# SiLU in place of tanh in the shared experts, four plain slot loads, the softplus series on ScalarE, and residual rows by transposing matmuls

### What is the reference?

```python
def _bi_wkv(r, k, v, w, u, time_emb):      # scans in both directions over t
    ...
    base = sigmoid(r) * (num / maximum(den, 1e-08))
    return base * (0.8 + 0.2 * tf)

def _L0_attn_ref(x, W_in, b_in, W_gate, b_gate, forget_lambda):
    alpha = exp(-8 * softplus(forget_lambda) * sigmoid(recurrence_gate))
    beta = sqrt(1.0 - alpha ** 2 + 1e-06)
    return _linear_scan(alpha, beta * sigmoid(input_gate) * x)

def _L0_ffn_ref(x, ...):
    ...                                     # top 2 of 8 by sigmoid(logits), normalized
    out = einsum('te,teh->th', comb, expert_out)     # silu(gate) * up, then down
    sgate = silu(einsum('th,jih->tji', xt, sg))
    sup = einsum('th,jih->tji', xt, su)
    return out + einsum('tji,jhi->th', sgate * sup, sd)

x = x + attn(wkv(x, f))
x = x + ffn(wkv(x, f))
```

### What does the change do?

The shared experts' activation is one Silu on ScalarE and one multiplication on VectorE, in place of a tanh and two VectorE instructions; the identity that adds the residual's rows is no longer doubled, and the base rows no longer halved. Those rows are put into PSUM by matmuls with `is_transpose=True`. Silu and exp are in different table sets, so the order of ScalarE's and VectorE's work in a batch is another, with other table loads, and six chunks instead of five stand ahead of the projection. The softplus series moves from GpSimd to ScalarE. Four visits instead of two have their rows loaded plainly; the third and fourth are turned by TensorE into a PSUM bank of their own and copied out by ScalarE.

```diff
@@ -52,14 +52,17 @@
 NXK = 3
+NXS = 4
 LAST = NTILES - 1
...
 W1 = CC * SEG + 1
-BEFORE_PROJECT = 5
+BEFORE_PROJECT = 6
 NPAR = 7 * CC
...
 ROW = C + 4
+NCOL = 88
+ODD = (15, 13, 11, 9, 7, 5, 3, 1)
 LIM = 30.0
...
@@ -287,14 +291,14 @@
                     ("sc", 2), ("lt", 2), ("ls", 2), ("ls2", 2), ("lp", 2), ("la", 2), ("lq", 2), ("lm", 2),
-                    ("ct", 4), ("ctt", 4), ("df", 4), ("os", 4), ("dec", 16), ("eps", 1), ("one", 1)):
+                    ("ct", 4), ("ctt", 4), ("df", 4), ("os", 4), ("dec", 16), ("eps", 1), ("one", 1), ("cf", 8)):
         col[name] = (at, n)
...
             COL_IN = dict(col)
-    assert at <= 84
+    assert at <= NCOL
     COND = PARIN[:, NPAR:].rearrange("p (b t) -> p b t", b=B)
@@ -349,6 +353,7 @@
     psGU = [flat[:, 0:3 * 512], flat[:, 3 * 512:6 * 512]]
+    psX = flat[:, 6 * 512:6 * 512 + C]
     psA = [flat[:, 6 * 512:6 * 512 + NLA * P], flat[:, 7 * 512:7 * 512 + I - NLA * P]]
@@ -409,17 +414,15 @@
-        for t in range(2):
+        for t in range(NXS):
             sp.dma_start(XS[:, t, :], tiles[:, ORDER[t], :]).then_inc(s_xs[t], 16)
-        for t in range(2, 2 + NXK):
-            load_slots(t)
-            if t == 2:
-                sp.wait_ge(s_base, B)
-                sp.dma_start(out_v[:, B - 1, :, :], BASE[:, :, :]).then_inc(s_out_stored, 16)
-        for t in range(2 + NXK, NTILES):
-            sp.wait_ge(s_xkt_done, t - NXK - 1)
-            sp.wait_ge(s_w_done, t - NXK + 1)
-            sp.wait_ge(s_ti_done, t - NXK + 1)
+        sp.wait_ge(s_base, B)
+        sp.dma_start(out_v[:, B - 1, :, :], BASE[:, :, :]).then_inc(s_out_stored, 16)
+        for t in range(NXS, NTILES):
+            if t >= NXS + NXK:
+                sp.wait_ge(s_xkt_done, t - NXS - NXK + 1)
+                sp.wait_ge(s_w_done, t - NXK + 1)
+                sp.wait_ge(s_ti_done, t - NXK + 1)
             load_slots(t)
@@ -428,15 +431,17 @@
         g.memset(ZROW[:, :], 0.0).then_inc(s_consts, 1)
-        g.memset(IDENT2[:, :], 0.0).then_inc(s_consts, 1)
+        g.memset(IDENTX[:, :], 0.0).then_inc(s_consts, 1)
         pool.wait_ge(s_consts, 4)
...
                         pattern=[[-1, P]], channel_multiplier=1).then_inc(s_ident_ok, 1)
-        g.affine_select(out=IDENT2[:, :], in_=IDENT2[:, :], compare_op=ALU.not_equal, fill=2.0, base=0,
+        g.affine_select(out=IDENTX[:, :], in_=IDENTX[:, :], compare_op=ALU.not_equal, fill=1.0, base=0,
                         pattern=[[-1, P]], channel_multiplier=1).then_inc(s_ident_ok, 1)
...
                         pattern=[[1, P]], channel_multiplier=-1).then_inc(s_tri0, 1)
+        for i, k in enumerate(ODD):
+            g.memset(par("cf", i, 1), 1.0 / k).then_inc(s_coef, 1)
         exact = dict(allow_small_or_imprecise_dtypes=True)
@@ -456,24 +461,8 @@
         pool.wait_ge(s_par3, 3)
-        g.tensor_tensor(par("ls2"), par("ls"), par("ls"), ALU.mult).then_inc(s_par3, 1)
-        pool.wait_ge(s_par3, 4)
-        g.tensor_scalar(par("lp"), par("ls2"), 1.0 / 17, 1.0 / 15, ALU.mult, ALU.add).then_inc(s_par3, 1)
-        step = 5
-        for k in (13, 11, 9, 7, 5, 3, 1):
-            pool.wait_ge(s_par3, step)
-            g.tensor_tensor(par("lp"), par("lp"), par("ls2"), ALU.mult).then_inc(s_par3, 1)
-            pool.wait_ge(s_par3, step + 1)
-            g.tensor_scalar(par("lp"), par("lp"), 1.0 / k, None, ALU.add).then_inc(s_par3, 1)
-            step += 2
-        pool.wait_ge(s_par3, step)
-        g.tensor_tensor(par("lp"), par("lp"), par("ls"), ALU.mult).then_inc(s_par3, 1)
-        pool.wait_ge(s_par3, step + 1)
-        g.tensor_scalar(par("lp"), par("lp"), -8.0, None, ALU.mult).then_inc(s_par3, 1)
-        g.tensor_scalar(par("lm"), par("lam"), 0.0, -4.0, ALU.max, ALU.mult).then_inc(s_par3, 1)
-        pool.wait_ge(s_par3, step + 3)
-        g.tensor_tensor(par("sc"), par("lp"), par("lm"), ALU.add).then_inc(s_sc_ok, 1)
-
+        g.tensor_tensor(par("ls2"), par("ls"), par("ls"), ALU.mult).then_inc(s_ls_ok, 1)
+        g.tensor_scalar(par("lm"), par("lam"), 0.0, -4.0, ALU.max, ALU.mult).then_inc(s_ls_ok, 1)
@@ -507,7 +496,8 @@
         pool.wait_ge(s_down_done, B)
-        pool.wait_ge(s_xk[2], 16 * CC * NQ)
+        for i in range(NXS):
+            pool.wait_ge(s_xs[i], 16)
         for m in range(2):
@@ -582,6 +572,25 @@
+        def softplus_scale():
+            act.wait_ge(s_ls_ok, 2)
+            act.wait_ge(s_coef, len(ODD))
+            for i in range(len(ODD)):
+                if i:
+                    act.wait_ge(s_series, CC * i)
+                for cc in range(CC):
+                    a.activation(par("lp", cc, 1), par("lp" if i else "ls2", cc, 1), ACT.Identity,
+                                 scale=par("ls2", cc, 1) if i else 1.0 / 17,
+                                 bias=par("cf", i, 1)).then_inc(s_series, 1)
+            act.wait_ge(s_series, CC * len(ODD))
+            for cc in range(CC):
+                a.activation(par("lp", cc, 1), par("lp", cc, 1), ACT.Identity,
+                             scale=par("ls", cc, 1)).then_inc(s_series, 1)
+            act.wait_ge(s_series, CC * (len(ODD) + 1))
+            for cc in range(CC):
+                a.activation(par("sc", cc, 1), par("lp", cc, 1), ACT.Identity, scale=-8.0,
+                             bias=par("lm", cc, 1)).then_inc(s_sc_ok, 1)
+
         def recurrence_gate(n, n1):
@@ -630,14 +639,13 @@
             act.wait_ge(s_out_stored, 16 * m1)
-            a.activation(BASE[:, :, :].rearrange("p t c -> p (t c)"), psB, ACT.Copy,
-                         scale=0.5).then_inc(s_base, 1)
-
-        def tanh_gate(m, c):
+            a.activation(BASE[:, :, :].rearrange("p t c -> p (t c)"), psB, ACT.Copy).then_inc(s_base, 1)
+
+        def gate_silu(m, c):
             act.wait_ge(s_gu_done, m * (NSH * IC) + (c + 1))
             if c >= 2:
-                act.wait_ge(s_tgg_done, m * (NSH * IC) + (c - 1))
-            a.activation(TG[:, c % 2, :], PS[:, c % 4, 0:T], ACT.Tanh, scale=0.5).then_inc(s_tg_done, 1)
+                act.wait_ge(s_act_done, m * (NSH * IC) + (c - 1))
+            a.activation(TG[:, c % 2, :], PS[:, c % 4, 0:T], ACT.Silu).then_inc(s_tg_done, 1)
@@ -660,10 +668,11 @@
         exp_ln_set()
+        softplus_scale()
         invert(0, 1, 0)
         exp_tanh_set()
-        act.wait_ge(s_sc_ok, 1)
         recurrence_gate(0, 1)
+        act.wait_ge(s_sc_ok, CC)
         alpha(0, 1)
@@ -679,45 +688,50 @@
         def batch(n, n1, m, last):
-            n2 = None if last else act.snap(n + 2)
-            decays(n, n1, 1)
+            act.wait_ge(s_z1, n)
+            exp_uk(n, n1, 1)
+            silu_tanh_set()
+            gate_silu(m, 0)
+            tanh_x(n, n1)
+            gate_silu(m, 1)
             rows(m, n)
-            exp_uk(n, n1, 1)
-            tanh_gate(m, 0)
-            tanh_x(n, n1)
-            tanh_gate(m, 1)
             exp_ln_set()
             invert(n, n1, 0)
-            exp_tanh_set()
-            tanh_gate(m, 2)
+            silu_tanh_set()
+            gate_silu(m, 2)
+            decays(n, n1, 1)
+            gate_silu(m, 3)
+            gate_silu(m, 4)
+            gate_silu(m, 5)
             recurrence_gate(n, n1)
+            exp_ln_set()
             alpha(n, n1)
-            tanh_gate(m, 3)
             alpha_square(n, n1)
-            tanh_gate(m, 4)
+            silu_tanh_set()
+            gate_silu(m, 6)
             input_gate(n, n1)
-            tanh_gate(m, 5)
-            if not last:
-                decays(n1, n2, 0)
+            gate_silu(m, 7)
             one_minus(n, n1)
-            tanh_gate(m, 6)
+            gate_silu(m, 8)
             sqrt_set()
             beta(n, n1)
-            exp_tanh_set()
-            tanh_gate(m, 7)
             exp_ln_set()
             invert(n, n1, 1)
-            exp_tanh_set()
-            tanh_gate(m, 8)
+            silu_tanh_set()
+            gate_silu(m, 9)
             tanh_x1(n, n1)
-            tanh_gate(m, 9)
+            exp_ln_set()
             if last:
...
                 a.activation(SC[:, :, :], LG[:, :, :], ACT.Exp).then_inc(s_r_e, 1)
+                silu_tanh_set()
+                base_rows(m, n)
             else:
+                n2 = act.snap(n + 2)
                 keys(n1, n2)
+                decays(n1, n2, 0)
+                base_rows(m, n)
                 exp_uk(n1, n2, 0)
-            base_rows(m, n)
@@ -725,9 +739,13 @@
         for c in range(NSH * IC):
-            tanh_gate(B - 1, c)
-        silu_tanh_set()
-
+            gate_silu(B - 1, c)
+
+
+        def slot_x(t, p):
+            act.wait_ge(s_xt_done, t + 1)
+            act.wait_ge(s_up_done, t - 1)
+            a.copy(XST[:, p, :, :].rearrange("p c n -> p (c n)"), psX).then_inc(s_xst_done, 1)
@@ -751,6 +769,8 @@
             shift(t - 1, (t - 1) % 2)
+            if t + 1 < NXS:
+                slot_x(t + 1, (t + 1) % 2)
             silu(t, t % 2)
@@ -890,21 +910,11 @@
-        def shared_mul(m, c):
-
+        def shared_act(m, c):
```

(83 more changed lines are left out.)

### What did one profiled run look like?

How to read it: one execution, slowest core, us unless ns; L and a number is a source line. 1 busy time by engine, 2 the same in 40 slices (tenths; PEclk the granted TensorE clock), 3 DMA queues, 4 the chain that set the end, 5 groups by cost and what they waited for, 6 DMA issues and landing times.

```text
span 322.4 us, 4485 instructions
## 1 busy us (share of the span) xinstructions
PE 277.5 (86%) x1201; PEld 200.8 (62%) x1201; DVE 231.5 (72%) x583; ACT 175.4 (54%) x387; POOL 76.8 (24%) x88
## 2 busy tenths in 40 slices
PE   0371977999899989999999869999999999999970
PEld 0250856889788978888885535655656556666650
DVE  5996899998999989968450645677667775677520
ACT  6439755957596558721301544556654665556610
POOL 6871000000000000004770203132413313323311
PEclk9995899999999999999999998999999999999995
DMA  7999970000000100599523863476754343343121
GB/s 238 437 362 366 426 329 0 0 0 33 0 0 0 35 1 0 200 379 379 205 100 90 301 229 40 51 227 97 226 103 56 42 52 41 49 56 37 16 33 16
DMA packets 35732, 42.33 MB, mean 131 GB/s; under 512 B 24704, under 2 KB 32896, under 8 KB 33920
## 3 DMA queue, kind: packets, MB, share of 16 engines
q1 hardware_dynamic: 30768, 28.81, 27.8%
q0 software_dynamic: 4800, 13.14, 16.6%
q10 hardware_dynamic: 144, 0.14, 0.3%
HBM read 32.96 MB, written 9.12 MB: 130 GB/s over the span
## 4 chain that ended last, share of the span: by engine, by line
PE 49%; DVE 12%; ACT 10%; POOL 10%; issue 8%; DMA 7%; SPq 3%; DVEq 0%; ACTq 0%; POOLq 0%
PE ps L1368 28%; PE ps L1369 8%; PE ps L1282 5%; POOL slots L490 5%; PE ps L1293 4%; DMA sb_slot_blocks<-slots 4%; PE ps L1244 2%; SPq L408 2%; POOL sb_params L467 2%; ACT L545 2%; POOL sb_params L465 1%; DVE sb_weights L858 1%; DMA out<-sb_weighted,sb_slot_token_idx 1%; DMA sb_weights<-fT 1%; ACT sb_z_first L583 1%
## 5 line engine op out<-in xcount | busy, mean ns | idle before, releaser
L744 ACT COPY sb_shared_act<-sb_w_in 32x160 f32<-32x160 f32 x190 | 61.2, 322 | 43.1 <-DVE sb_w_in L1202 41.2
L1368 PE MATMUL ps<-sb_weights,sb_slot_x_t 128*128 x192 | 72.7, 529 | 3.2 <-DVE sb_weighted L1215 3.1
L1282 PE MATMUL ps<-sb_x_t,sb_weights 128*128 128x256 f32 x320 | 71.7, 381 | 0.9 <-DVE sb_shared_act L902 0.9
L1282 PEld LDWEIGHTS ps<-sb_x_t,sb_weights 128*128 128x128 f32 x320 | 59.9, 190 | 11.0 <-DVE sb_shared_act L902 3.2
L505 POOL DMA_INDIRECT out<-sb_weighted,sb_slot_token_idx x24 | 37.4, 1556 | 93.6 <-DMA out<-sb_weighted,sb_slot_token_idx 50.3
L1368 PEld LDWEIGHTS ps<-sb_weights,sb_slot_x_t 128*128 128x128 f32 x192 | 36.6, 193 | 36.8 <-issue 35.2
L1195 DVE TENSOR_TENSOR sb_shared_act<-sb_shared_act,ps 128x640 f32<-128x640 f32 x20 | 16.4, 821 | 42.7 <-PE ps L1368 33.5
L490 POOL DMA_INDIRECT slots<-sb_x_rows,sb_slot_idx x16 | 15.7, 984 | 126.1 <-DVE sb_slot_idx L1112 121.6
L1368 PE MATMUL ps<-sb_weights,sb_shared_act 128*128 x160 | 38.3, 387 | 1.5 <-ACT sb_shared_act L744 1.0
L1293 PE MATMUL ps<-sb_weights,sb_shared_act 128*128 128x256 f32 x160 | 36.2, 381 | 0.7 <-DVE sb_shared_act L902 0.7
L1368 PEld LDWEIGHTS ps<-sb_weights,sb_shared_act 128*128 128x128 f32 x160 | 30.4, 193 | 7.7 <-issue 3.6
(11 more groups left out here) (185 smaller groups left out, 370.3 us busy)
## 6 DMA issues: line engine op xcount, KB each, us to landing
sb_weights<-wall SPq DMA_DIRECT2D x10, 1920.0 KB, 14.7
slots<-sb_zero_row SPq DMA_DIRECT2D x1, 2600.0 KB, 24.1
sb_slot_blocks<-slots SPq DMA_DIRECT2D x144, 16.0 KB
out<-sb_base_rows SPq DMA_DIRECT2D x4, 256.0 KB, 3.0
sb_weights<-fT SPq DMA_DIRECT2D x1, 768.0 KB, 5.5
sb_weights<-xT SPq DMA_DIRECT2D x1, 768.0 KB, 7.0
out<-sb_weighted,sb_slot_token_idx POOLq DMA_INDIRECT x24, 3.8
sb_slot_meta<-slots SPq DMA_DIRECT2D x18, 2.0 KB, 2.1
```

The source lines that it names most:

```text
L744: last = a.copy(dst, src)
L1282: last = mm(PS[:, c % 4, g * T:(g + 1) * T], WE[:, E + j, a0:a0 + P], X2T[:, hc, :], start=(hc == 0), stop=(hc == CC - 1))
L1368: return mm(out_cols, lhsT, wflat[:, bass.ds(e * WCOLS + a0, n)], start=start, stop=stop)
```

### How fast was the old version?

| what | value |
|---|---|
| median of three runs | 325.12 us (324.88 to 326.26) |
| the profiled execution | 324.5 us, its span 322.4 us |
| TensorE busy | 277.5 us, 86% |
| VectorE busy | 231.5 us, 72% |
| ScalarE busy | 175.4 us, 54% |
| GpSimd busy | 76.8 us, 24% |
| mean granted TensorE clock | 0.967 |

### What was predicted before the run?

Time was placed at the start (ScalarE waiting for GpSimd), the batch loop (TensorE nearly never idle, chain through DVE and ScalarE) and the expert stage's block load. 2.2 + 3.0 + 1.4 + 4.3 = 10.9 us, so 314.4 us, range 310.5 to 319.5.

### Faster or slower?

Run time went down by 2.6%.

The kernel went from 325.07 us to 317.04 us (315.84 to 317.51), a ratio of 0.974 with a 95% interval of 0.971 to 0.977: 8.0 us less, where the prediction's sum was 10.9. The profiled execution's span went from 322.4 to 314.6 us, 7.8 us less.

A forecast was written before the change was run, and what follows sets the result against it.

The forecast's parts named there:

- The start: First gate, waiting for GpSimd's series: twenty ScalarE instructions, 3.5 to 4 us, fit 4.29 us of idle; 2.2 us saved.
- The batches: Batch loop and what follows its last projection: 3.0 us saved in the loop, some 1.4 us behind it.
- the loop: From one projection to the next: 34 us a batch goes to 33.0 us, 1.0 us a batch, 3.0 in all.
- behind the last projection: Ahead of the router: one chunk less stands there, which with the residual saves some 1.4 us.
- VectorE's saved instructions: Batch loop: VectorE loses ten 0.41 us instructions, three or four of them ahead of the projection.
- the share of the residual by transposing matmuls: Residual in the batch loop: one-pass transposes save 0.5 us, putting TensorE's floor at about 31.9 us a batch.
- The new table loads: ScalarE in the loop: three to four more loads of 1.28 us, two between recurrence gate and input gate.
- The visits: Entry of the expert stage: plain loads remove the block-load stall, 3.1 us on TensorE plus about 1.2 us of clock.
- Its clock part: Entry of the expert stage: about 1.2 us for the 8 us slice in which the granted clock was 0.8.
- The rival that the time goes up: Loop's three table loads a batch fully on the chain, 11.5 us; expert stage awaits second weights: about 330 us; slower 0.05.

### Why was the prediction right in the whole, and wrong at the start?

**The main cause of the 8.0 us** is two gains: 4.7 us in the batches, through VectorE's ten instructions less a batch together with the sixth chunk ahead of the projection, and 4.5 us in the visits up to the first mixed one, through the plain loads. Putting a second VectorE instruction back for each chunk cost 5.2 us (322.47 us to 317.25); going back to two plain loads brought 3.7 us of the 4.5 back at that place and cost 2.3 us in all (319.53 us). Against them stands a loss at the start, the series on ScalarE: with the series alone put back on GpSimd the kernel took 314.56 us, 2.5 to 2.7 us less.

**The start: wrong, and the one step that failed outright.** The prediction took the first gate's wait of 5.41 us for GpSimd's series as 2.2 us to be gained, and sized twenty small ScalarE instructions at 3.5 to 4 us, which would fit an idle time of 4.29 us. They took 6.4 us (10.71 to 17.10). At 0.19 to 0.21 us each, as the tiny ScalarE instructions with constant scale and bias take in the kernel before, twenty make some 4 us; those of the series take scale and bias from memory, a column per partition, nearly all of them both. The changed kernel's trace, all sixteen of that line (min/median/max, ns):

```profile
L582 ACT ACTIVATE sb_params<-sb_params x16: 279/372/388, 10.7 to 15.7; 128x1 f32<-128x1 f32 x16
```

The Trainium skill, page "ScalarE: Activation LUTs", section "What ACT_TABLE_LOAD costs", gives 186 ns for constants and some 93 ns more for each such column operand. The trace agrees: the median of 372 ns is 186 + 2 x 93. Since each step of the polynomial needs the one before, a pair of instructions took 0.67 us (5.37 us for eight pairs). The excess over the idle time pushed the first inverse from 14.74 to 17.01, and with it the projection that the gate waits for (18.54 to 20.53), so the wait for the scale was traded for a later input: what was left of the gain was 0.1 us at VectorE's next input (28.84 to 28.71). Then a VectorE instruction of 0.69 us took 1.46 us (L896, issued at 28.71), because it now fell together with GpSimd's 1.47 us addition (28.16 to 29.63), whose input from VectorE had also come 2.2 us later. These 0.77 us turned the small gain into the loss of 0.6 us. They repeat: in a second profiled execution of the changed kernel the same instruction took 1.46 us against GpSimd's from 28.96 to 30.42, and with the series on GpSimd, where the two do not meet, it takes 0.69 us. By the Trainium skill, page "SBUF — State Buffer", section "Who interferes with whom", the two engines share a port pair as an exclusive lock, and a VectorE instruction with two inputs in SBUF, as this one is, contends with a GpSimd instruction that reads SBUF. The trace agrees that they contend; L896 ends 0.54 us after GpSimd's, which is less than its own 0.69 us, so that it was kept out until GpSimd's end is not shown.

The start came out 0.6 us longer instead of 2.2 us shorter, 2.8 us apart; that is nearly all of the miss, since the prediction's sum was 10.9 us and 8.0 us were measured, and the smaller errors elsewhere nearly cancel. (10.9 us off 325.1 are 314.2 us, not the 314.4 that it gives.) Part of the 0.6 us is not the series': counted from ScalarE's last tanh ahead of it (8.54, 8.79 and, in the second execution, 9.59), the first transposes came after 25.9 us before and 26.3 us in both executions after, so the series and what it pushed lost 0.4 us. With the series on GpSimd and the wait for the scale moved behind the gate they came after 25.0 us, and by the clock of the trace 0.7 us earlier than before the change; that much of the 2.2 us was there.

**The batches: the sum right, its parts only in part.** Forecast were 3.0 us in the loop and 1.4 us behind the last projection, 4.4 us; measured were 3.2 and 1.5 us, 4.7 in all. From one projection to the next it was to be 33.0 us and was 33.15 and 32.32 us (34.09 and 33.95 before); the first batch, up to its projection, gained 0.6 us (15.66 to 15.06). Right was that VectorE's saved instructions count because the chain passes VectorE ahead of the projection. Wrong was the share of the residual by transposing matmuls: 0.5 us a batch was taken off TensorE's work, but in the later batches TensorE waited for VectorE at the next projection anyway, and with ordinary matmuls the time was the same, 317.23 us; only in the first batch, where it did not wait, they may have counted. The new table loads, eleven more of 1.28 us (36 after, 25 before), were no trouble where the prediction feared them: from the recurrence gate to the end of the second inverse one batch took 12.20 us before (86.23 to 98.43) and 12.12 us after (85.33 to 97.45). Two of the eleven were not in the source at all. The trace shows them in the middle of L555, at the loop's head, one in each of the loop's two passes (37.64 and 71.04):

```profile
71.04 1.28 ACT L555 ACT_TABLE_LOAD   x1
...
74.55 0.38 ACT L648 ACTIVATE sb_tanh_gate<-ps 128x256 f32<-128x256 f32 x1
...
74.97 0.42 DVE L916 TENSOR_TENSOR sb_shared_act<-sb_tanh_gate,ps 128x256 f32<-128x256 f32 x1 [0.60 <-ACT sb_tanh_gate L648]
```

VectorE waits 0.60 us for the first Silu behind it. The last batch, which is outside the loop and lacks this load, is 0.83 us shorter; before the change the two differed by 0.14 us. That the load is the reason was read from the trace and not tried.

**What the sixth chunk and VectorE's time are worth does not add up,** and one reason is seen. Each undone by itself gave back the batches' whole gain: 5.2 us for the VectorE step, 5.3 us for five chunks with ScalarE's order mended. In both, TensorE's wait ahead of a projection grew to 2.48 us and more, the granted clock fell to 1.2 GHz, and that projection took 5.4 us instead of 3.72: 1.7 us each time, once and twice in the profiled executions, and with the VectorE step the clock fell once more behind the last batch, which cost 1.3 us. In the changed kernel the waits are 0.15, 1.81 and 0.97 us, and the clock stays whole in the batches behind the first. How the 4.7 us would divide at a whole clock stays open.

**The visits: right in cause, near in size.** The block load of the fourth visit held VectorE, and weighted() behind it held TensorE for 3.1 us; both went. Forecast were 4.3 us, measured 4.5 us to the first mixed visit. In one of two profiled executions GpSimd's chain of additions to DRAM gave 0.6 us back at the end: each takes about 4.6 us from issue to issue, and the last was issued 2.04 us after its rows were ready, not 1.44; in the other it was 1.45 and nothing was lost. The prediction had looked at TensorE alone there. Its clock part, 1.2 us, was there in the kernel before: the 4.64 us of work behind the wait took 3.39 us with two plain loads put into the changed kernel, where the wait came back with 3.51 us and the clock stayed whole.

**The rival that the time goes up** by three table loads a batch on the chain did not come: they fell into time in which ScalarE had waited for TensorE or VectorE (the waits of ScalarE for the projection in the batches went from 3.8 us to 1.0 us at the longest). Three loads of 1.28 us are 3.8 us a batch, and each batch got shorter.

### What carries over to other kernels?

Before moving a chain of tiny instructions to another engine, take their length from a row with the same kinds of operands, multiply by the length of the chain, and compare with the idle time in front of the next long instruction there; a wait that is removed counts only if what else the waiter needs does not move. A wait for a late value can cost less when it is moved to the instruction that uses the value than when the value is made elsewhere: that alone gave 0.7 us here. And look at what the moved work will run beside: the later VectorE instruction met GpSimd's and took 0.77 us longer. In a loop that several engines share, an in-order engine's place for each piece of work belongs to the order on the engine that produces it: one number changed alone cost 15 us.

### What did the runs show of the hardware that was not expected?

- Waits of TensorE of 2.48, 2.50, 2.73, 3.44 and 3.59 us ahead of a projection were followed by a granted clock of about half, and 5.4 to 6.6 us for the projection instead of 3.72; the waits of 1.83 us and less at the same place were not. But the length of the wait does not decide it alone: in the kernel before, a wait of 3.04 us was followed by a projection of 3.72 us at the full clock (50.11), and in the visits the clock fell at a wait of 3.08 us in the kernel before (0.55 in the mean of 192 to 194 us) and not at one of 3.51 us with two plain loads.
- The clock's low stretch at the start is not the same length in all kernels. Windows of 35 to 37 us, of the kernel before and then of the changed one (the granted clock is the third number from the end):

```profile
35.00:37.00 2.00, 2.00 (x19) 2.00 (x18) 1.45 (x2) 2.00 (x6) 0.00 (x0) 0.95 0.99 415
```

```profile
35.00:37.00 2.00, 1.92 (x10) 1.92 (x10) 1.18 (x4) 1.61 (x4) 0.00 (x0) 0.50 1.02 426
```

  The kernel before is at 1.2 GHz from about 25 to 35.2 us, the changed kernel from 26.8 to 40.5 (27.6 to 41.3 in the second execution). The work beginning 0.6 us later is not the reason: with the series on GpSimd it begins 0.7 us earlier than in the kernel before, and the clock is low from 25.3 to 38.9. Why it comes back later was not found. The longer low stretch falls into the first batch, where TensorE all but never waits ahead of the projection at 50.14 (0.15 us).
- ScalarE's table load takes 1.28 us, and the next instruction begins right behind it (9.42 to 10.71).
